# Two more runs of zero products in the prologue, and a swap moved ahead of two copies

**Profile.** One profiled execution on the slowest core, in us unless ns is written; L12 is line 12 of the kernel. 1 busy time (PEld: TensorE's weight loads), 2 busy tenths in 40 slices (PEclk: granted clock), 3 DMA queues, 4 the chain that ended last, 5 costly groups with the idle time before them and its releaser, 6 DMA issues.

```text
span 257.0 us, 3909 instructions
## 1 busy us (share of the span) xinstructions
PE 249.7 (97%) x1268; PEld 206.8 (80%) x1268; DVE 195.2 (76%) x464; ACT 182.8 (71%) x344; POOL 97.7 (38%) x139
## 2 busy tenths in 40 slices
PE   6899999999999999999999999999999999999994
PEld 5878676888888888888888888888888888888882
DVE  4799999899877995799759976998678966335222
ACT  2389998698678965899289947895689746745530
POOL 4227319135902592059403870359018004500000
PEclk9869999999999999999999999999999999999999
DMA  6999900600020002000010002000200020002002
GB/s 199 418 401 397 358 11 0 234 16 0 3 82 0 3 1 82 0 4 0 33 49 3 0 0 85 1 0 0 84 0 0 0 82 3 1 0 84 0 0 82
DMA packets 9331, 17.44 MB, mean 68 GB/s; under 512 B 864, under 2 KB 5088, under 8 KB 9184
## 3 DMA queue, kind: packets, MB, share of 16 engines
q1 hardware_dynamic: 8880, 16.78, 17.8%
q10 hardware_dynamic: 432, 0.43, 0.5%
HBM read 13.01 MB, written 4.19 MB: 67 GB/s over the span
## 4 chain that ended last, share of the span: by engine, by line
PE 81%; DVE 9%; issue 5%; POOL 2%; DMA 1%; ACT 1%; DVEq 0%; POOLq 0%; ACTq 0%
PE ps_ff L1090 12%; PE ps_ff L1092 11%; PE ps_ff L1091 11%; PE ps_h L1090 11%; PE ps_h L1092 11%; PE ps_h L1091 11%; PE ps_q L1184 2%; PE ps_q L1174 2%; PE ps_p L1090 2%; PE ps_p L1092 2%; PE ps_p L1091 2%; PE ps_p L1135 2%; DMA pk<-in_pk 1%; DVE y L600 1%; DVE stats_a L492 1%
## 5 line engine op out<-in xcount | busy, mean ns | idle before, releaser
L891 ACT ACTIVATE h<-ps_h,pk 128x512 f32<-128x512 f32 x64 | 44.3, 692 | 47.3 <-PE ps_h L1092 46.6
L639 DVE TENSOR_TENSOR hl<-h,hh 128x512 fp32r<-128x512 f32 x64 | 43.4, 689 | 17.3 <-ACT hh L892 17.3
L1090 PE MATMUL ps_ff<-hh,w2l 128*128 128x512 f32 x128 | 52.1, 407 | 0.2 <-DVE hl L639 0.2
L1090 PE MATMUL ps_h<-vh,w1l 128*128 128x512 f32 x128 | 51.7, 404 | 0.1
L1092 PE MATMUL ps_h<-vh,w1h 128*128 128x512 f32 x128 | 50.3, 393 | 0.0
L1092 PE MATMUL ps_ff<-hh,w2h 128*128 128x512 f32 x128 | 50.2, 392 | 0.0
L1091 PE MATMUL ps_h<-vl,w1h 128*128 128x512 f32 x128 | 50.0, 391 | 0.0
L1091 PE MATMUL ps_ff<-hl,w2h 128*128 128x512 f32 x128 | 49.9, 389 | 0.0
L892 ACT ACTIVATE hh<-ps_h,pk 128x512 fp32r<-128x512 f32 x64 | 44.2, 691 | 0.0
L374 POOL TENSOR_TENSOR var_b<-mv_b,ln_eps 128x4 f32<-128x4 f32 x7 | 3.5, 499 | 85.0 <-DVE mv_b L614 85.0
L1092 PEld LDWEIGHTS ps_h<-vh,w1h 128*128 128x128 f32 x128 | 24.1, 188 | 5.6
(11 more groups left out here) (162 smaller groups left out, 462.1 us busy)
## 6 DMA issues: line engine op xcount, KB each, us to landing
y<-in_xt SPq DMA_DIRECT2D x8, 512.0 KB, 11.1
xs<-in_xr SPq DMA_DIRECT2D x7, 512.0 KB, 12.2
out_y<-y SPq DMA_DIRECT2D x14, 256.0 KB, 2.5
wall<-in_wall SPq DMA_DIRECT2D x1, 1280.0 KB, 12.0
w<-in_w SPq DMA_DIRECT2D x2, 512.0 KB, 10.2
y<-in_w SPq DMA_DIRECT2D x2, 512.0 KB, 13.5
wall<-in_wall SPq DMA_DIRECT2D x3, 256.0 KB, 6.8
xs<-in_xr SPq DMA_DIRECT2D x2, 256.0 KB, 4.5
```

The source lines that it names most:

```text
L639: dve.tensor_tensor(hl[:, f % HS, :], h[:, f % HS, :], hh[:, f % HS, :].bitcast(F32), ALU.subtract)\
L891: act.activation(h[:, f % HS, :], ps_h[:, f % 2, :], ACT.Gelu_apprx_tanh, bias=vec(V_B1 + f))
L1090: pe.matmul(dst, wl, ah, start=start, stop=False)
```

**Old kernel.**

| what | value |
|---|---|
| time, median of 3 (range) | 258.06 us (258.03 to 258.39) |
| profiled execution | 258.85 us, its span 257.0 us |
| PE busy | 249.7 us (97%) |
| DVE busy | 195.2 us (76%) |
| ACT busy | 182.8 us (71%) |
| POOL busy | 97.7 us (38%) |
| mean granted TensorE clock | 0.986 |
| chain that ended last, by engine | PE 81%, DVE 9%, issue 5% |

**Computes.**

```python
mod = t @ Wm + bm
shift_a, scale_a, gate_a, shift_ff, scale_ff, gate_ff = jnp.split(mod, 6, axis=-1)
y_mod = _ln(y) * (1 + scale_a[:, None]) + shift_a[:, None]
a_y = _s5(y_mod, Lam_re, Lam_im, B_re, B_im, C_re, C_im, D_diag, log_step)  # 64 complex states
y = y + gate_a[:, None] * a_y
scale_c, shift_c = jnp.split(t @ Wc + bc, 2, axis=-1)
y_norm = _ln(y) * (1 + scale_c[:, None]) + shift_c[:, None]
y_mod = y_norm * (1 + scale_ff[:, None]) + shift_ff[:, None]
h = jax.nn.gelu(y_mod @ W1 + b1)      # W1: 256 x 1024
return y + gate_ff[:, None] * (h @ W2 + b2)
```

**Change tried.**

`keep_busy` runs once more ahead of the modulation's shift and once more behind its gate. The later runs are renumbered, and with `ZEROS_BEFORE` the wait for `shift_made` moves to the run behind the gate. On ACT `swap_drive(0, 1)` now stands ahead of `high_w1(2)` and `high_w1(3)`.

```diff
--- before.py
+++ after.py
@@ -42,7 +42,7 @@
     ND = D // P
     NF = F // P
     NM = 16
-    ZEROS_BEFORE = 3
+    ZEROS_BEFORE = 4
     HS = 4
     XR = 5
     N_CHUNK = 4
@@ -1013,9 +1013,9 @@
             act.wait_ge(cab_loaded, 16)
             act.wait_ge(k_i2_made, 1)
             act.activation(c_tmp[:, :], cab[:, 1, :], ACT.Copy, scale=sc[:, 29:30]).then_inc(c_tmp_made, 1)
+            swap_drive(0, 1)
             high_w1(2)
             high_w1(3)
-            swap_drive(0, 1)
             act.wait_ge(ct_made, 1)
             act.activation(cth[:, :], ct[:, :], ACT.Copy).then_inc(c_high, 1)
             high_w2(0)
@@ -1255,14 +1255,16 @@
             keep_busy(1)
             keep_busy(2)
             modulate_scale()
+            keep_busy(3)
             modulate_shift()
             turn_x(0, 0)
             modulate_gate()
+            keep_busy(4)
             modulate_drive()
             sum_drive(0, 0)
             turn_x(0, 1)
             sum_low_w(0)
-            keep_busy(3)
+            keep_busy(5)
             modulate_rest(0)
             sum_drive(0, 1)
             modulate_rest(1)
@@ -1281,12 +1283,12 @@
             turn_x(1, 1)
             turn_yn(0, 0)
             sum_low_w(5)
-            keep_busy(4)
+            keep_busy(6)
             sum_drive(1, 0)
             turn_yn(0, 1)
             sum_low_w(6)
             sum_drive(1, 1)
-            keep_busy(5)
+            keep_busy(7)
             sum_low_w(7)
             f1(0, 0)
             f1(0, 1)
```

**Outcome.** Change in run time: +0.61%.

The changed kernel took 260.30 us in the median of 12 executions, the kernel before 258.19 us; the ratio is 1.0061, with a 95% interval of 1.0036 to 1.0086. It is slower by about 1.6 us, where no change was the likeliest case.

| mean granted clock | executions of the changed kernel, us |
|---|---|
| 0.999 to 1.0 | 258.94, 258.98, 258.99, 259.36 |
| 0.987 | 260.20, 260.27, 260.33, 260.46, 260.63, 260.69 |

A forecast was written before the change was run, and what follows sets the result against it. VectorE was taken to set the pace at the start, with a nearly unbroken row of TensorE products past 40 us. Adding +0.2 us for the shift and 0 for the swap gave 258.3 us, 8 times in 10 between 257.6 and 259.1 us.

The forecast's parts named there:

- the likeliest case: Whole kernel: time within 0.2% of the kernel before, chance 0.48; likeliest time 258.3 us.
- The step that failed: Behind the gate: second run delays drive's sums about 0.9 us, won back if the clock does not fall at 11 us.
- the sum, 0.2 us for the shift and 0 for the swap: Whole kernel: +0.2 us from the first run ahead of the shift, nothing from the moved swap.
- The way named as the other side: Second run at half clock costs 1.8 us, VectorE waits for sequence 0's drive; about 259.0 us; slower by over 0.2%: 0.35.
- The shift's 0.2 us: Ahead of the shift: four zero products overhang TensorE's 0.56 us weights wait by some 0.2 us, moving VectorE as much.
- The swap's zero: Near 21.88 us: VectorE's 0.36 us swap wait goes, but it waits for ScalarE's copy for c instead; nothing won.

**Why the prediction was wrong.**

**The main cause.** The two new runs of zeros kept TensorE's clock full past 11 us, so TensorE got through its prologue work early and paused for VectorE, and in most executions the clock then fell to half near 20 us, where TensorE's work is on the chain. The kernel with both runs of zeros and the swap left in its old place, profiled in such an execution (260.26 us, mean clock 0.987), had the clock at 0.50 from 20 to 26 us, and from VectorE's start on the shift to the first product of the second feed-forward layer it took 36.18 us, against 34.26 us before: 1.92 us. Six of the ten executions compared of the changed kernel had that mean clock. Four more zero products in the 0.94 us pause ahead of the sums of sequence 1's drive kept the clock full, and brought the ratio to the kernel before from 1.0061 to 1.0015 (260.30 us to 258.43 us). No trace was taken of the changed kernel itself in a long execution; that these are the late fall rests on their clock and time, on the kernel with the zeros and the old order of the swap, and on the filled pause.

**The step that failed** is that the second run would cost nothing if the clock did not fall at 11 us, because the drive's sums and the turn behind it would win its time back. They did win it back: behind the drive's sums TensorE even waited 0.54 us for its next input. But the sum, 0.2 us for the shift and 0 for the swap, had no term for the clock falling later, and by the profile that shows this it is worth 1.92 us. In the profile before, the fall at 11 us was free: at half the clock TensorE was busy for 5.79 of the 6 us from 11 to 17 us, and VectorE, which set the pace there, did not wait for it. Without that fall TensorE stood still for 0.54 and 0.94 us, and the fall came where the sums of sequence 0's states and the turn behind them hold VectorE, which waited 0.85 and 0.77 us for them.

**The way named as the other side** was slower, by the second run at half the clock. The side was right and the mechanism was not, so that chance came true by luck: in every profile with the second run it ran at the full clock (1.16 to 1.17 us for four products), and in none of them did VectorE wait for sequence 0's drive.

**The shift's 0.2 us** was too small for the typical execution. It does not follow from the figures given for it either: four zero products of 1.09 us less a wait of 0.56 us are 0.53 us. In the profiled execution the shift's sums started 0.22 us later and VectorE's work on the shift 0.12 us later (10.17 against 10.05 us), because TensorE had waited 0.56 us for the shift's weights in the profile before. That wait is not always there: it was 0.17 us in the profile of the kernel with only the second run and the moved swap, and with the swap moved and no zeros added the sums of scale and shift ran without a gap. With the run behind the gate left out, which leaves no late fall, the kernel was at 1.0017 (1.0000 to 1.0034), some 0.4 us; with both runs and both pauses filled, at 1.0020. The sum is then 0.6 x 1.92 us = 1.15 us for the late fall and about 0.4 us for the first run, against the measured 0.0061 x 258.19 us = 1.57 us. The 0.4 us is at the edge of its interval, and the moved swap alone shows as much, so this split is less sure than the 1.92 us. For the first run speaks that, with only the second run and the moved swap, the eight executions with a clock of 0.993 or more took 258.07 us in the mean, against 258.12 us for the kernel before beside them.

**The swap's zero** held where the clock did: VectorE waited 0.35 us for the high part of c in place of 0.36 us for the swap. Alone, with the clock falling between 10 and 11 us, the moved swap had ScalarE wait 0.58 us for the drive's sums, and the kernel was at 1.0016 (0.9996 to 1.0036), which no more than allows a small loss.

The Trainium skill, TensorE: Matmul & The Clock Gate, section "What's actually happening", says that the gate goes by TensorE's recent activity, in a rhythm of its own that does not start anew with the kernel, so that the same kernel can differ from run to run. The runs here agree: the same changed kernel had mean clocks of 0.999 and 0.987, 1.4 us apart. The same page of the Trainium skill, TensorE: Matmul & The Clock Gate, section "HAM oscillation — how this bites in real kernels", describes a fall behind long pauses for transfers. The late fall here is of another kind: in the kernel with both runs of zeros and the old order of the swap, the longest pause listed between TensorE's first product and the fall was 0.94 us, a wait for VectorE.

**What to carry to other kernels.**

A half-clock stretch that is off the path can be worth leaving alone: see which engine sets the pace there, and ask where the clock will fall next if it doesn't fall here. If zero products are added, look for the pauses that they open behind them. Filling these took the late fall away here, but no kernel with added zeros was faster than the one before, so leaving the zeros out was the better choice. Look at the granted clock of all timed executions before trusting one trace: the profiled execution showed +0.2 us of span where the mean was +1.6 us.

**What was not expected of the hardware.**

With both runs of zeros and the swap in its old place the clock fell near 20 us although TensorE had no listed pause longer than 0.94 us between its first product and the fall, and was busy for 1.11 us of the 2 us up to 19 us; four more zero products, 1.18 us long in the timeline, were enough to keep it full in all 12 executions of the changed kernel with them. A stretch at half the clock had no fixed price: from 11 to 17 us it cost nothing in the profile before, from 20 to 26 us 1.92 us. That the early fall is always free is not shown: of 52 more executions of the kernel before, three had a mean clock of 0.980 and took 259.15 to 259.69 us, over 1 us above their median, and none of them was traced. Executions at 264.4 us and above, with a mean clock of 0.964 to 0.968, came only in the three kernels with the second run and an unfilled later pause; no trace shows what they lose.
